# A decoder layer on one core: shared sums, one expert, one weight load and the side steps of VectorE put at other places in the order

## The edit

- The copy of the shared experts' sums out of PSUM (`sums`) comes behind the first routed expert of a tile; it was ahead of it.
- In bound periods the last expert of the tile before stands behind `finish` (the output projection of the attention); it was ahead of it.
- SyncE issues the load that waits for expert 5 ahead of the second block's output rows in periods that also have an older tile (period 7).
- The tables of steps: in free periods the routing starts at step 85 (83), the places at 93 (91), the rows at 94 (92), the scatter at 95 (92). In bound periods the division by the sums of the softmax is at 44 or 43 (41), the residual of the first bound period at 53 (49), the routing at 60 or 55 (58), places and rows at 64 and 65 or both at 63 (66 and 67), the scatter at 66 or 63 (70). Where rows and scatter have the same step, all eight scatters are issued at once.

```diff
-BEHIND = {False: EXPERTS[LATE:], True: (REST, None, REST + 1, None, None)}
+BEHIND = {False: EXPERTS[LATE:], True: (REST, None, None, REST + 1, None)}
...
                     if f is not None:
                         store_tile(f)
-                    for e in EXPERTS[1:5]:
+                    for e in EXPERTS[1:6]:
                         used(m, e)
-                    if f is None:
-                        used(m, 5)
                     outputs(1)
-                    for e in EXPERTS[5 if f is not None else 6:REST]:
+                    for e in EXPERTS[6:REST]:
                         used(m, e)
...
                     first_rows(m, bounds_of_tile[m][NSH][0])
-                    sums(m)
...
                         routed(m, e, base, *bounds_of[e])
                         hi = bounds_of[e][1]
+                        if e == NSH:
+                            sums(m)
...
-                    jobs += [(at["scatter"] + i, lambda i=i: scatter(m, i)) for i in range(MOVES)]
+                    jobs += [(at["scatter"] + (i if at["scatter"] > at["rows"] else 0), lambda i=i: scatter(m, i)) for i in range(MOVES)]
...
-                for part, lag in enumerate(ROUTE_LAGS):
-                    if t == at["routing"] + lag:
+                for part in range(len(ROUTE_PARTS) - 1):
+                    if t == (at["routing"] if part < 5 else at["places"] if part == 5 else at["rows"]):
                         routing(m, part)
...
-ROUTE_LAGS = 0, 0, 0, 0, 0, 8, 9
-
-FREE_AT = {1: 1, "caps": 46, "minima": (40, 42, 43, 44), "divided": 61, "resid": 66, 2: 66, "routing": 83, "gather": 82, "scatter": 92, "combine": 101, 3: 112}
-BOUND_AT = {"gated": 3, 0: 3, "x_plus": 12, 1: 13, "minima": (22, 22, 23, 24), "divided": 41, "resid": 49, 2: 49, "routing": 58, "scatter": 70}
-LATER_AT = {"gated": 3, 0: 3, "x_plus": 13, 1: 13, "minima": (20, 21, 22, 23), "divided": 41, "resid": 49, 2: 49, "routing": 58, "gather": 54, "scatter": 70, "combine": 63, 3: 72}
+
+FREE_AT = {1: 1, "caps": 46, "minima": (40, 42, 43, 44), "divided": 61, "resid": 66, 2: 66, "routing": 85, "places": 93, "rows": 94, "gather": 82, "scatter": 95, "combine": 101, 3: 112}
+BOUND_AT = {"gated": 3, 0: 3, "x_plus": 12, 1: 13, "minima": (22, 22, 23, 24), "divided": 44, "resid": 53, 2: 53, "routing": 60, "places": 64, "rows": 65, "scatter": 66}
+LATER_AT = {"gated": 3, 0: 3, "x_plus": 13, 1: 13, "minima": (21, 22, 23, 24), "divided": 43, "resid": 49, 2: 49, "routing": 55, "places": 63, "rows": 63, "gather": 54, "scatter": 63, "combine": 66, 3: 75}
```

## What the kernel has to compute

```python
x = layernorm(x + recurrence(x))       # 16 heads of 16, a scan over 1024 tokens
x = layernorm(x + cross_attention(x, ctx))
x = layernorm(x + ffn(x))

def step(S, (q, k, v, a, gf)):         # S: 16 x 16 for each batch and head
    S1 = S + outer(a, k @ S)
    S2 = exp(gf)[:, None] * S1
    S3 = S2 + outer(a, k @ S2) + outer(k, v)
    return S3, q @ S3
# out = stack([0, 0, o]).reshape(3 * N)[-N:]: the output of token j goes to one place in three,
# and only the last third of the scan is ever used; then gate, norm, W_out

def ffn(x):
    balanced = sigmoid(x @ cent.T + bias)          # 8 routed experts, the top 2 of each token
    w = softmax(sigmoid(x @ cent.T)[top2])
    shared = sum(gelu(x @ Wfc_sh[n].T) @ Wproj_sh[n].T for n in range(2))
    routed = sum(w[e] * (gelu(x @ Wfc_r[e].T) @ Wproj_r[e].T) for e in top2)
    return x + shared + routed
```

## Where the time went without the edit

| | us |
|---|---|
| median of 3 runs | 2361.93 (2358.36 to 2362.13) |
| the profiled execution, its own time | 2360.04 |
| its span in the profile | 2358.3 |

### Profiler output for the unedited kernel

One profiled execution on the slowest core, in us unless ns is written; L12 is line 12 of the kernel. 1 busy time (PEld: TensorE's weight loads), 2 busy tenths in 40 slices (PEclk: granted clock), 3 DMA queues, 4 the chain that ended last, 5 costly groups with the idle time before them and its releaser, 6 DMA issues.

```text
span 2358.3 us, 33767 instructions
## 1 busy us (share of the span) xinstructions
PE 1746.6 (74%) x10398; PEld 1323.8 (56%) x10398; DVE 2018.6 (86%) x5733; ACT 683.7 (29%) x1363; POOL 1188.9 (50%) x1487
## 2 busy tenths in 40 slices
PE   4258987988798889888978540268887777778983
PEld 2145766666666666666657420155575556656673
DVE  5999999999999999999899998989999999831000
ACT  1132234313431343134313110171223621134121
POOL 2544354555456545554574569465684565222203
PEclk8568998999989999999999865567898788978997
DMA  8100342344233423342335220000244013341353
GB/s 262 40 1 21 129 142 83 113 140 144 93 100 136 148 84 112 137 145 84 104 105 165 92 93 16 21 1 0 95 154 166 13 52 125 125 153 59 105 174 114
DMA packets 175118, 238.65 MB, mean 101 GB/s; under 512 B 28657, under 2 KB 148074, under 8 KB 174954
## 3 DMA queue, kind: packets, MB, share of 16 engines
q1 hardware_dynamic: 140874, 194.46, 24.6%
q10 hardware_dynamic: 27936, 25.44, 3.3%
q0 software_dynamic: 6144, 16.79, 2.2%
HBM read 202.09 MB, written 33.16 MB: 100 GB/s over the span
## 4 chain that ended last, share of the span: by engine, by line
DVE 59%; PE 16%; POOL 10%; issue 7%; ACT 5%; DMA 2%; SPq 0%; POOLq 0%; ACTq 0%; DVEq 0%; PEldq 0%
DVE ps L1611 13%; DVE ps L1592 11%; DVE prod L1584 8%; DVE terms L1599 8%; DVE terms L1594 5%; PE ps L648 3%; DVE rec_out L1538 2%; PE ps L639 2%; DVE rec_in L1538 2%; DVE oprod L1564 2%; PE ps L521 2%; PE ps L575 1%; PE ps L584 1%; PE ps L508 1%; PE ps L436 1%
## 5 line engine op out<-in xcount | busy, mean ns | idle before, releaser
L1611 DVE TENSOR_REDUCE ps<-terms 128x64 f32<-128x320 f32 x1024 | 447.0, 480 | 0.0
L1592 DVE TENSOR_REDUCE ps<-prod 128x16 f32<-128x272 f32 x1024 | 395.6, 430 | 0.0
L639 PE MATMUL ps<-xg,fc 128*128 128x128 f32 x2848 | 348.8, 282 | 48.4 <-DMA pj<-in_wpT 22.4
L1599 DVE TENSOR_TENSOR terms<-ps,rec_out 128x256 f32<-128x256 f32 x1024 | 380.0, 411 | 0.0
L1584 DVE TENSOR_TENSOR prod<-ps,rec_in 128x256 f32<-128x256 f32 x1024 | 379.2, 410 | 0.0
L639 PEld LDWEIGHTS ps<-xg,fc 128*128 128x128 f32 x2848 | 337.8, 197 | 69.9 <-issue 59.1
L648 PE MATMUL ps<-pj,hT 128*128 128x256 f32 x1424 | 342.1, 395 | 30.5 <-ACT hT L927 30.5
L648 PEld LDWEIGHTS ps<-pj,hT 128*128 128x128 f32 x1424 | 271.4, 196 | 85.4 <-ACT hT L927 49.4
L575 PE MATMUL ps<-xtf,fc 128*128 128x512 f32 x512 | 247.2, 622 | 5.0 <-ACT vec L803 3.4
L584 PE MATMUL ps<-pj,hT 128*128 128x256 f32 x1024 | 236.2, 381 | 0.0
L584 PEld LDWEIGHTS ps<-pj,hT 128*128 128x128 f32 x1024 | 194.6, 191 | 57.0 <-issue 34.5
(11 more groups left out here) (235 smaller groups left out, 3041.1 us busy)
## 6 DMA issues: line engine op xcount, KB each, us to landing
fc<-in_wfcT SPq DMA_DIRECT2D x80, 1024.0 KB, 5.2
pj<-in_wpT SPq DMA_DIRECT2D x80, 1024.0 KB, 8.0
xg_rows<-in_rows ACTq DMA_DIRECT2D x105, 128.0 KB, 2.0
out_rows<-y ACTq DMA_DIRECT2D x89, 128.0 KB, 5.7
in_rows<-o_rows SPq DMA_DIRECT2D x2, 2176.0 KB, 17.4
out_rows<-o_rows SPq DMA_DIRECT2D x2, 2176.0 KB, 17.1
xtp<-in_xT SPq DMA_DIRECT2D x32, 128.0 KB, 2.6
xin<-in_x SPq DMA_DIRECT2D x8, 512.0 KB, 6.9
```

Of the source, the lines that this page charges most:

```text
L639: i = mm(ps[:, UP + g // 4, g % 4 * P:(g % 4 + 1) * P], fc[:, par, c, g * P:(g + 1) * P], xg[:, c], start=c == 0, stop=c == KC - 1)
L1592: red(SE[:, old, cols, HD:EH].rearrange("p v n -> p n v"), prod[:, c % PLACED, :, cols, 0:HD + 1], AX.X, ALU.add).then_inc(step_done, 1)
L1599: tt(terms[:, cols, :, 0:NV], SE[:, old, cols, HD:EH].unsqueeze(2).to_broadcast([P, HC, HD, NV]), rec_out[:, c].unsqueeze(1).to_broadcast( ...
L1611: red(SE[:, new, cols, 0:HD], terms[:, cols, :, 0:NV + 1], AX.X, ALU.add).then_inc(step_done, 1)
```

## Timing with the edit

Run time went down by 0.84%.

The changed kernel took 2339.63 us (median of 5 runs, 2333.54 to 2343.88) beside 2358.36 us for the kernel before in the same comparison: ratio 0.9916, 95% interval 0.9897 to 0.9935.

The account below looks back on a forecast made before the run. Bounds: VectorE's scan, up to about 2058 us, then TensorE's work on the last bound tile. Terms 11 + 8 - 3 + 11 + 3 = 30 us, less a little for GpSimd collisions, gave 2334 us, 2322 to 2350 in 8 of 10 cases.

Parts of the forecast that it names:

- The router's scores in the free periods: Scan on VectorE, four free periods: routing two steps later removes most of 14.1 us of waits, 11 us won.
- The steps in the two bound periods: Bound periods: division three and two steps later wins about 8 us; routing three steps earlier in period 7 may lose 3.
- The load ahead of the output rows: Behind the scan: TensorE no longer waits 19.86 us for expert weights; projection of the gated rows starts about 11 us earlier.
- The expert behind the projection: Behind the scan: fills TensorE's 6.43 us wait for normalization but no longer hides under the softmax sums; 3 us won.
- The moved sums: Copy of the shared experts' sums: lies beside a longer row load, so it gives nothing.
- The strongest case against: Seven periods: GpSimd's scatter burst and later scatters make each wait some 5 us more, 2370 us; slower was given 0.05.

## Review

### Why the prediction was right in direction and range, and where its parts were not

The kernel became 18.7 us faster. The forecast was 2334 us, a gain of 28 us on the 2361.9 us then known; the measured 2339.6 us lies closer to it than the gain does, as the kernel before itself took 2358.4 us in that comparison, and as one term that was sized too small made up for a part of one that had the wrong sign. That is luck. What the gain is made of: side jobs of VectorE (DVE) that no longer stop the scan, and weights that no longer wait behind the scan's last stores; what kept it from being larger is the expert that was moved behind the output projection of the attention, which cost some 12 us. "Free" are the five tiles whose work does not need the scan's output, "bound" the three whose work does. Point by point:

- **The router's scores in the free periods: 11 us predicted, 11.3 measured in the run with this part alone.** VectorE runs the scan as one chain and stopped in four free periods, 14.1 us in all, because the scores were not there at step 83. With only the free periods' steps moved (routing 83 to 85, and what follows it) the waits fell to 2.8 us and the scan's last two blocks started 12.4 us earlier; that kernel took 2346.6 us where the kernel before took 2356.6 (95% interval of the ratio 0.9936 to 1.0002). In the whole change the waits fell from 14.1 to 3.5 us. They did not come back at a later place, so TensorE's work is not what a free period waits for.
- **The steps in the two bound periods: 8 us predicted for the softmax sums and minus 3 for scores that are asked for earlier; 11 us measured with the expert in its old place. This term was sized too small.** In the kernel with all of the change but the moved expert, the stretch from the first bound period to the scan's end took 569.8 us where it took 580.8. Waits are 7.0 us of it: 10.3 us for the softmax sums before, and then 0.2 for them, 0.7 for the scores and 2.4 at the next side job, the residual sum behind the attention's projection, to which a part of the wait had moved. A cast of 128 x 8 numbers that took 1.96 us in the second bound period, and 0.17 us behind the change, is 1.8 us more. The rest was not traced, and the steps were not run alone. With the moved expert too, the waits for the softmax sums were 2.4 us, but 2.5 stood at the residual and 6.6 at the scores, and the stretch took 579.5 us.
- **The load ahead of the output rows: 11 us predicted, 8 measured.** TensorE had stood 19.86 us for weights whose load was queued behind stores that wait for the scan. With this edit alone the kernel was 7.7 us faster. The projection of the gated rows started 10.3 us earlier behind the scan's end, near what was predicted. The term that was left out is its length: it took 5.4 to 6.3 us in the kernels that have the edit instead of 3.72, because TensorE, which ran an expert just ahead of it before, had now idled 9 to 25 us; in the changed kernel the granted clock was 0.50 (1.2 GHz) from 2045 to 2060 us. The Trainium skill, TensorE: Matmul & The Clock Gate, section "What's actually happening", says that activity releases the throttle; the trace agrees.
- **The expert behind the projection: it was predicted to fill a wait of TensorE and to win 3 us net; it lost some 12. This is the step that failed, and the main reason why the kernel won 18.7 us and not 30.** With the expert put back ahead of the projection and all else as changed, the kernel took 2326.3 us (30.3 us less than the kernel before in that comparison); with it behind, 2339.6. I had counted that the expert fills the 6.43 us in which TensorE waited for the normalization, and overlooked what it did in its old place. Its store, which takes 5.7 us from issue to landing, lay under projection and normalization there; ScalarE waits for that store ahead of the copies that feed the router, so in the new place it stood idle for the store, 5.98 us behind the scan and 6.52 us in the last period of the scan, where VectorE then stops 6.6 us for the scores. With the expert left in its new place and only that wait put behind the copies, the kernel took 2327.2 us. So nearly all of the loss is the store's wait.
- **The slow projection is real but small.** In the new order TensorE idles 4.19 us under the softmax sums, and the projection ran at a granted clock of 0.50 in 12.6 us instead of 6.9. With the store's wait out of the way the stretch from the division by the softmax sums to the shared experts was 29.2 us with the slow projection and 27.8 with the fast one, and the wait for the scores in the scan's last period 2.5 and 0.7 us; so, net of what the expert hides, it cost between 1 and 2 us in each of the two places.
- **The moved sums** (the copy of the shared experts' sums) were counted as nothing and never run alone. The row load that they stood beside, 5.8 us, is on the chain of waits in both kernels; their own share stays open.
- **The strongest case against**, that GpSimd's burst of scatters holds up the scan's output sums, did not come: the waits for these sums are 8.1 us in both kernels.

### What to carry to other kernels

When work moves behind another piece, follow what it leaves behind as well as the engine that runs it: here its last store, which an in-order engine awaited ahead of copies that did not need it, cost more than the idle time that the move filled. An in-order queue that mixes loads with stores waiting for a late event should have each ready load ahead of them. A side job in a serial chain no longer stops it if it stands as late as its input comes; the wait's rows give the number of steps. See whether the next side job then takes the wait over, as the residual did here.

### What the runs showed of the hardware that was not expected

Identical orders of instructions gave stretches of different length by where the granted clock fell. Between the scan's end and the division the kernel before took 84.9 us, and with the free periods' steps alone, which change nothing there, 78.1. A row of the window view (first the kernel before, then the other; the columns are those of the window rows above) shows it: the turning of the attention weights, up to the division, ran at 0.69 against 1.00 of the clock. In period 7 it was the same: in three kernels with one order of instructions there, VectorE waited 3.5, 6.5 and 9.0 us for the softmax sums where the granted clock from 95 to 110 us behind the start of block 14 was 1.00, 0.80 and 0.73.

```profile
2115.80:2142.80 27.00, 24.16 (x332) 0.69 0.01 2
```

```profile
2106.30:2126.50 20.20, 17.04 (x333) 1.00 0.01 2
```

So a single profile of this kernel, and even one stretch of it, can be 7 us off the next. A difference between two profiles counts where a wait explains it or where the granted clock was the same.

A small VectorE instruction can take as long as the GpSimd instruction beside it. In period 0 of the kernel before:

```profile
204.26 1.27 POOL L1147 TENSOR_TENSOR vec<-fbuf,vec 128x512 f32<-128x512 f32 x1
204.30 1.27 DVE L1391 TENSOR_TENSOR rbuf<-rbuf,index 128x32 f32<-128x32 f32 x1
...
205.60 1.26 POOL L1148 TENSOR_TENSOR zp<-vec 128x512 f32<-128x512 f32 x1
205.61 0.19 DVE L1393 TENSOR_REDUCE rone<-rbuf 128x4 f32<-128x32 f32 x1
205.83 1.08 DVE L1395 TENSOR_TENSOR rbuf<-index,rone 128x32 f32<-128x32 f32 x1
```

The median of the first VectorE instruction is 0.192 us. The two with two inputs end with the GpSimd instruction beside them, within 0.05 us; the reduction, which has one, took its 0.19 us. The Trainium skill, SBUF — State Buffer, section "Terms", says that VectorE and GpSimd arbitrate for a shared pair of ports, that it is held for a whole instruction, and that the loser fully blocks; the trace agrees for the instructions with two inputs.

In period 7 of the kernel before it is a cast. It ends with the GpSimd sum beside it, again within 0.05 us:

```profile
1947.61 2.41 POOL L1071 TENSOR_TENSOR y_out<-y_out,y_back 128x1024 f32<-128x1024 f32 x1
...
1948.09 1.96 DVE L1444 CAST rows<-row_of 128x8 int32<-128x8 f32 x1
```

It took 1.95 to 2.18 us there in the three profiles with the old steps in the bound periods, and 0.17 us in the three with the new ones. So a side job's step also decides which GpSimd instruction it falls beside, and the waits do not show that cost: it is in VectorE's busy time.
